# Attention scores of the first layer: three bank pairs, evenly placed maxima matmuls, and sums inverted between block transposes

## What was changed

The score tiles take banks 2 to 7 in three pairs. The third pair is the banks of the outputs (6) and of the sums (7), so an output is copied to SBUF by ScalarE as soon as it is whole, and the matmuls that write these banks wait for the tiles, and the other way round. The maxima matmuls stand at 16 places spread over all 80 of a head's stage, up to the last. The sums of a head wait for no maximum. VectorE turns the sums in blocks of 32 x 32, inverts one column of each block (16 numbers a partition), and turns them back, broadcast, into the bank.

```diff
-ST_BANK = 2
+SUM_BANK = 7
+ST_BANK, ST_SLOTS = 2, 3
...
 def sum_bank(h):
 
-    return O_BANK if h == HEADS - 1 else 0
+    return 0 if h == HEADS - 2 else SUM_BANK
+def st_bank(t):
+    return ST_BANK + 2 * (t % ST_SLOTS)
...
+    MAXIMA_AT = (0, 5, 10, 16, 21, 26, 31, 37, 42, 47, 52, 58, 63, 68, 73, 79)
+    def maxima_tile(h, j):
+        if h == 0:
+            return j % 2, j // 2
+        halves = [at % 2 for at in MAXIMA_AT]
+        return halves[j], halves[:j].count(halves[j])
...
-            bank = ST_BANK + 2 * (t % 2)
+            bank = st_bank(t)
...
-            nc.scalar.activation(o_stage[:, 0, :], ps[:, O_BANK + h % 2, :], ACT.Copy).then_inc(o_hi_done, 1)
+            nc.scalar.activation(o_stage[:, 0, :], o_raw[:], ACT.Copy).then_inc(o_hi_done, 1)
+        def output_copy(b, h):
+            if h >= 1:
+                act.wait_ge(o_done, b * HEADS + h)
+            act.wait_ge(pv_ready, b * HEADS + h + 1)
+            nc.scalar.activation(o_raw[:], ps[:, O_BANK, :], ACT.Copy).then_inc(o_copied, 1)
...
                 if h >= 1:
                     output_hi(b, h - 1)
+                output_copy(b, h)
...
-        def row_max(b, h, step):
+        def row_max(b, h, j):
+            c, step = maxima_tile(h, j)
             t, half = step // 2, step % 2
-            for c in range(2):
-                dve.wait_ge(s_ready, b * HEADS * 2 * QT + (h * QT + step) * 2 + c + 1)
-                nc.vector.tensor_reduce(half_max[:, c * QT // 2 + t, half:half + 1], ps[:, c, :], AX_X, ALU.max, negate=True
-                                        ).then_inc(max_done, 1)
+            dve.wait_ge(s_ready, b * HEADS * 2 * QT + h * 2 * QT + j + 1)
+            nc.vector.tensor_reduce(half_max[:, c * QT // 2 + t, half:half + 1], ps[:, j % 2, :], AX_X, ALU.max, negate=True
+                                    ).then_inc(max_done, 1)
...
             dve.wait_ge(sum_ready, b * HEADS + h + 1)
-            nc.vector.reciprocal(r_bc[:], ps[:, sum_bank(h), :]).then_inc(inv_done, 1)
+            r = ps[:, sum_bank(h), :]
+            nc.vector.transpose(sum_t[:].rearrange("p g c -> p (g c)"), r).then_inc(sum_turned, 1)
+            dve.wait_ge(sum_turned, b * HEADS + h + 1)
+            nc.vector.reciprocal(inv_t[:], sum_t[:, :, 0]).then_inc(inv_done, 1)
             dve.wait_ge(inv_done, b * HEADS + h + 1)
-            o = ps[:, O_BANK + h % 2, :]
-            nc.vector.tensor_tensor(o, o, r_bc[:], ALU.mult).then_inc(o_scaled, 1)
+            nc.vector.transpose(r, inv_t[:].unsqueeze(2).broadcast_to([P, BANK // 32, 32])).then_inc(inv_turned, 1)
+            dve.wait_ge(o_copied, b * HEADS + h + 1)
+            dve.wait_ge(inv_turned, b * HEADS + h + 1)
+            nc.vector.tensor_tensor(o_raw[:], o_raw[:], r, ALU.mult).then_inc(o_scaled, 1)
             if between is not None:
                 norm_stats(b + 1, *between)
             dve.wait_ge(o_hi_done, b * HEADS + h + 1)
-            nc.vector.tensor_tensor(o_stage[:, 1, :], o, o_stage[:, 0, :].bitcast(F32), ALU.subtract).then_inc(o_done, 1)
+            nc.vector.tensor_tensor(o_stage[:, 1, :], o_raw[:], o_stage[:, 0, :].bitcast(F32), ALU.subtract).then_inc(o_done, 1)
...
-        def scores(b, h, step, c):
+                        scores(b, 0, 2 * early_step(i, k) + c)
+        def scores(b, h, j):
+            c, step = maxima_tile(h, j)
             s, t, half = h % SLOTS, step // 2, step % 2
-            if step == 0 and c == 0:
+            if j == 0:
                 pe.wait_ge(qk_loaded[s], b * ((HEADS + 2 - s) // SLOTS * 64) + (h // SLOTS + 1) * 64)
-                if h >= 3:
-                    pe.wait_ge(inv_done, b * HEADS + h - 2)
-            if not (h == 0 and step == 0):
-                pe.wait_ge(max_done, b * HEADS * 2 * QT + (h * QT + step) * 2 + c - 1)
+            if not (h == 0 and j < 2):
+                pe.wait_ge(max_done, b * HEADS * 2 * QT + h * 2 * QT + j - 1)
             rows = slice(c * HD, (c + 1) * HD)
-            nc.tensor.matmul(ps[:, c, :], q_hi[rows, s, t * P:(t + 1) * P], k_hi[rows, s, half * BANK:(half + 1) * BANK],
+            nc.tensor.matmul(ps[:, j % 2, :], q_hi[rows, s, t * P:(t + 1) * P], k_hi[rows, s, half * BANK:(half + 1) * BANK],
                              start=True, stop=True).then_inc(s_ready, 1)
...
-            return nc.tensor.matmul(ps[:, ST_BANK + 2 * (t % 2) + c, :], keys, queries, start=(n == 0), stop=(n == 3))
-        def step(b, h, t, more):
-            if more:
-                scores(b, h + 1, t, 0)
+            return nc.tensor.matmul(ps[:, st_bank(t) + c, :], keys, queries, start=(n == 0), stop=(n == 3))
+        def tile_free(b, h, t):
             if t == 0:
                 pe.wait_ge(lo_loaded[h % 2], b * 4 * 64 + (h // 2 + 1) * 64)
                 pe.wait_ge(shift_in[h % 2], b * 4 * 64 + (h // 2 + 1) * 64)
-            if h == 0 and t < 2:
+            if t >= ST_SLOTS:
+                pe.wait_ge(exp_done, b * HEADS * KT + h * KT + t - ST_SLOTS + 1)
+            elif h == 0 and t < 2:
                 pe.wait_ge(qk_lo_done, b * QK_ITEMS + (14, 16)[t])
-            else:
-                pe.wait_ge(exp_done, b * HEADS * KT + h * KT + t - 1)
-            scores_turned(b, h, t, 1, 0)
-            scores_turned(b, h, t, 0, 0)
-            scores_turned(b, h, t, 1, 1)
-            scores_turned(b, h, t, 0, 1)
-            if more:
-                scores(b, h + 1, t, 1)
-                scores_turned(b, h, t, 0, 2)
-                scores_turned(b, h, t, 1, 2)
-            else:
-                scores_turned(b, h, t, 1, 2)
-                scores_turned(b, h, t, 0, 2)
-            scores_turned(b, h, t, 0, 3)
-            scores_turned(b, h, t, 1, 3).then_inc(st_ready, 1)
+            elif h >= 1 and t == 2:
+                pe.wait_ge(o_copied, b * HEADS + h)
+                if h >= 2:
+                    pe.wait_ge(o_scaled, b * HEADS + h - 1)
+        def head_scores(b, h):
+            last = h == HEADS - 1
+            count = [0, 0]
+            for i in range(8 * KT if last else 10 * KT):
+                c = i % 2
+                if not last and i in MAXIMA_AT:
+                    scores(b, h + 1, MAXIMA_AT.index(i))
+                    continue
+                t, n = divmod(count[c], 4)
+                if n == 0 and count[1 - c] <= count[c]:
+                    tile_free(b, h, t)
+                product = scores_turned(b, h, t, c, n)
+                count[c] += 1
+                if n == 3 and count[1 - c] >= count[c]:
+                    product.then_inc(st_ready, 1)
+                if last and count == [5 * 4, 5 * 4]:
+                    sums_across(b, h - 1)
 
         def sums_across(b, h):
             pe.wait_ge(acc_done, b * HEADS * ADDS + (h + 1) * ADDS)
+            if h < HEADS - 2:
+                pe.wait_ge(exp_done, b * HEADS * KT + (h + 1) * KT + 6)
             for c in range(2):
                 last = nc.tensor.matmul(ps[c * HD:(c + 1) * HD, sum_bank(h), :], ones[:],
                                         acc[:, h % 2, c * BANK:(c + 1) * BANK], start=True, stop=True)
             last.then_inc(sum_ready, 1)
 
         def values(b, h):
-            e = h % 2
-            if h >= 2:
-                pe.wait_ge(o_done, b * HEADS + h - 1)
             for k in range(KT):
-                pe.wait_ge(exp_done, b * HEADS * KT + h * KT + k + 1)
+                pe.wait_ge(exp_done, b * HEADS * KT + h * KT + max(k + 1, 6))
                 for c in range(2):
-                    last = nc.tensor.matmul(ps[c * HD:(c + 1) * HD, O_BANK + e, :], v_sb[:, k, h * HD:(h + 1) * HD],
+                    last = nc.tensor.matmul(ps[c * HD:(c + 1) * HD, O_BANK, :], v_sb[:, k, h * HD:(h + 1) * HD],
                                             pt[:, k, c * BANK:(c + 1) * BANK], start=(k == 0), stop=(k == KT - 1))
             last.then_inc(pv_ready, 1)
...
             for h in range(HEADS):
-                for t in range(KT):
-                    step(b, h, t, h < HEADS - 1)
-                    if h == HEADS - 1 and t == KT // 2:
-                        pe.wait_ge(inv_done, b * HEADS + h - 1)
-                        sums_across(b, h - 1)
+                head_scores(b, h)
                 if 1 <= h < HEADS - 1:
-                    pe.wait_ge(max_done, b * HEADS * 2 * QT + (h + 2) * 2 * QT - 1)
                     sums_across(b, h - 1)
                 values(b, h)
 
-            pe.wait_ge(inv_done, b * HEADS + HEADS - 1)
+            pe.wait_ge(o_scaled, b * HEADS + HEADS - 1)
             pe.wait_ge(o_moved, b * HEADS * 32 + 2 * 32)
             project(b, 0, range(0, 6))
...
-            pe.wait_ge(o_done, b * HEADS + HEADS - 1)
             sums_across(b, HEADS - 1)
```

More of the change, by code:

```diff
@@ L96, in layer0 @@
     o_stage = sb("o_stage", [P, 2, BANK], F32R)
-    r_bc = sb("r_bc", [P, BANK])
+    o_raw = sb("o_raw", [P, BANK])
     ones = sb("ones", [P, HD])
@@ L109, in layer0 @@
     gn = sb("gn", [P, 64])
+    sum_t = sb("sum_t", [P, BANK // 32, 32])
```

(26 more changed lines are left out.)

## The computation

```python
h = group_norm(x, gn_scale, gn_bias)                       # 32 groups
q, k, v = split(qkv_w @ h + qkv_b)                         # 8 heads of 64 channels
attn = softmax(einsum('bhcn,bhcm->bhnm', q / 8, k))        # 1024 x 1024 a head
out = einsum('bhnm,bhcm->bhcn', attn, v)
x1 = x + proj_w @ out + proj_b
# second layer: one attention of 64-channel queries and keys over x1 (not touched)
```

## The kernel as it stood

| | |
|---|---|
| median of 3 runs | 2655.91 us |
| the profiled execution | 2657.12 us, span 2655.3 us |
| granted TensorE clock, mean | 1.00 of full speed |
| TensorE matmuls | 2600.2 us busy, 98% of the span |
| VectorE | 1785.0 us, 67% |
| ScalarE | 940.7 us, 35% |
| GpSimd | 1071.6 us, 40% |
| L481, VectorE, maxima | 1024 of 687 ns |
| L323, ScalarE, exponentials | 512 of 1027 ns |
| L294, GpSimd, additions | 384 of 2379 ns, 64 of 2398 ns |
| L493, VectorE, reciprocals | 64 of 3357 ns |

### Its profile

How to read it: one execution, slowest core, us unless ns; L and a number is a source line. 1 busy time by engine, 2 the same in 40 slices (tenths; PEclk the granted TensorE clock), 3 DMA queues, 4 the chain that set the end, 5 groups by cost and what they waited for, 6 DMA issues and landing times.

```text
span 2655.3 us, 39013 instructions
## 1 busy us (share of the span) xinstructions
PE 2600.2 (98%) x13824; PEld 1816.7 (68%) x13824; DVE 1785.0 (67%) x2531; ACT 940.7 (35%) x1158; POOL 1071.6 (40%) x453
## 2 busy tenths in 40 slices
PE   6999999999999999999999999999999999999998
PEld 5665765666586567557655765675578888888887
DVE  5688479658847874885688479658665565556555
ACT  2343144225414431441343145224442343234322
POOL 0496079329805950991397079319900000000000
PEclk9999999999999999999999999999999999999999
DMA  3662554265345535543653455255343222322222
GB/s 135 183 151 76 170 138 114 88 197 141 79 145 166 127 102 174 124 100 106 192 141 87 159 139 124 88 187 119 75 157 107 71 79 69 100 76 78 72 94 79
DMA packets 149210, 319.19 MB, mean 120 GB/s; under 512 B 22992, under 2 KB 23632, under 8 KB 149072
## 3 DMA queue, kind: packets, MB, share of 16 engines
q1 hardware_dynamic: 146512, 317.09, 41.9%
q10 hardware_dynamic: 2560, 0.26, 0.1%
HBM read 176.50 MB, written 100.66 MB: 104 GB/s over the span
## 4 chain that ended last, share of the span: by engine, by line
PE 87%; issue 5%; DMA 3%; DVE 2%; ACT 1%; SPq 1%; POOL 1%; POOLq 0%; DVEq 0%; ACTq 0%
PE ps L635 15%; PE ps L676 15%; PE ps L1127 13%; PE ps L607 13%; PE ps L626 7%; PE ps L697 7%; PE ps L685 6%; PE ps L1078 4%; PE ps L1087 2%; PE ps L665 2%; PE ps L1099 2%; DMA l_k_ll<-l_k_ll 2%; PE ps L1069 1%; ACT pt L323 1%; POOL acc L294 1%
## 5 line engine op out<-in xcount | busy, mean ns | idle before, releaser
L294 POOL TENSOR_TENSOR acc<-acc,pt 128x1024 f32<-128x1024 f32 x384 | 913.4, 2379 | 30.1
L481 DVE TENSOR_REDUCE half_max<-ps 128x1 f32<-128x512 f32 x1024 | 657.0, 687 | 149.4 <-PE ps L626 149.1
L323 ACT ACTIVATE pt<-ps 128x1024 f32<-128x1024 f32 x512 | 523.3, 1027 | 361.0 <-PE ps L635 359.4
L294 POOL TENSOR_TENSOR acc<-pt 128x1024 f32<-128x1024 f32 x64 | 153.5, 2398 | 807.8 <-ACT pt L323 807.8
L626 PE MATMUL ps<-k_hi_rows,q_hi_rows 64*128 64x512 f32 x1024 | 445.4, 466 | 7.4 <-DVE half_max L481 6.5
L676 PE MATMUL ps<-pt,v_sb 128*64 128x512 f32 x2048 | 451.1, 593 | 0.0
L676 PEld LDWEIGHTS ps<-pt,v_sb 128*64 128x64 f32 x2048 | 145.7, 137 | 289.1 <-issue 267.9
L607 PE MATMUL ps<-ho,wqkv_hi 128*128 128x512 f32 x1024 | 323.3, 397 | 0.0
L635 PE MATMUL ps<-q_hi_rows,k_hi_rows 64*128 64x512 f32 x1024 | 312.0, 438 | 5.1 <-ACT pt L323 5.1
L626 PEld LDWEIGHTS ps<-k_hi_rows,q_hi_rows 64*128 64x128 f32 x1024 | 175.8, 183 | 169.7 <-DVE half_max L481 66.6
L635 PE MATMUL ps<-q_lo_rows,k_hi_rows 64*128 64x512 f32 x1024 | 268.4, 392 | 0.0
(11 more groups left out here) (108 smaller groups left out, 3719.6 us busy)
## 6 DMA issues: line engine op xcount, KB each, us to landing
k_hi_rows<-k_hi_scratch SPq DMA_DIRECT2D x128, 256.0 KB, 4.8
k_lo_rows<-k_lo_scratch SPq DMA_DIRECT2D x128, 256.0 KB, 4.4
ho<-o_stage SPq DMA_DIRECT2D x128, 256.0 KB, 3.7
x_sb<-x_scratch SPq DMA_DIRECT2D x36, 512.0 KB, 4.9
x_res<-x_scratch SPq DMA_DIRECT2D x66, 256.0 KB, 3.0
xb<-x SPq DMA_DIRECT2D x32, 512.0 KB, 5.8
q_hi_scratch<-pt SPq DMA_DIRECT2D x64, 256.0 KB, 2.6
q_lo_scratch<-pt SPq DMA_DIRECT2D x64, 256.0 KB, 3.1
```

The lines of the kernel that those rows point to most:

```text
L294: nc.gpsimd.tensor_tensor(sums, pt[:, 0, :] if j == 1 else sums, pt[:, j, :], ALU.add).then_inc(acc_done, 1)
L323: nc.scalar.activation(pt[:, t, :], ps[:, bank:bank + 2, :].rearrange("p a n -> p (a n)"), ACT.Exp).then_inc(exp_done, 1)
L481: nc.vector.tensor_reduce(half_max[:, c * QT // 2 + t, half:half + 1], ps[:, c, :], AX_X, ALU.max, negate=True).then_inc(max_done, 1)
```

## On the chip

The edit saved 0.86% of the run time.

The changed kernel takes 2634.92 us (median of 4 runs, 2633.41 to 2635.42) against 2656.76 us for the kernel before, measured beside it on the same chip (median of 4): a ratio of 0.9914, 95% interval 0.9897 to 0.9931. The gain is 21.8 us. The forecast of 2613 us was a gain of 43 us; the measured time lies 0.1 us inside the upper end of its range.

A forecast was written before the change was run, and what follows sets the result against it. In the first layer TensorE was taken as the bound, but VectorE as pacing a head's score stage. Per batch 4.35 us (heads 0 to 6) plus 1.0 (last head), times 8, gave 43 us: 2655.9 - 43 = 2613 us, range 2600 to 2635.

The forecast's parts named there:

- VectorE's maxima pace the stage: Score stage of a head: 16 maxima back to back take 10.26 us; TensorE alone would need 9.2 us.
- the sums start near 9.7 us: End of an ordinary head's score stage: sums start near 9.7 us instead of 10.46, after fourteen maxima at 9.51 us.
- 0.1 us more for gaps: Ordinary head's score stage: allowance for gaps from the coarser spacing, leaving 0.65 us gained for each of six heads.
- The sums' freedom from the last maxima: End of a head's score stage: sums have their own bank and wait for no maximum; no separate size given.
- about 1 us of the 1.7 stays: Last head of an image: scores and sums shrink from 10.1 to about 8.4 us, but GpSimd's additions leave about 1 us.
- the time of GpSimd's additions: Last head: additions end at 487.04, only 1.2 us ahead of the sums needing them, and can hardly move earlier.
- The cheaper inversion: VectorE behind the scores: frees about 2 us a head where VectorE idles anyway, so 0 us gained.
- The copy of the output on ScalarE: Ends about 1 us ahead of the third tile, which takes its bank: 0 us.
- holding the third score tile of a head: Slower case: copy queued in ScalarE holds that tile about 1 us beyond the gain; near 2678 us, slower chance 0.06.
- The third pair of banks: Last head: scores and sums wait for exponentials in two slots, 10.1 us; with three slots about 8.4 us.

## Afterwards

### Why the prediction was right in its direction and its gain twice too large

The main cause of the gain of 21.8 us is the later place of the last maxima matmuls: an ordinary head's score stage went from 10.46 to 10.15 us, in 56 heads. With the maxima matmuls put back at every fifth place alone, the stage was 10.45 us again and the kernel took 2651.3 us, 16 us more than the change. The rest comes from the last head of each image: 0.51 us each in the change, 4 us in all, and 0.78 us each, 6 us in all, with the old places. The direction was right for the reason given, but that 2634.9 us still lies within 2600 to 2635 is luck: the gain is half of the forecast.

- That VectorE's maxima pace the stage and TensorE's own time does not: borne out. Sixteen maxima took 10.26 us before and 10.4 after, back to back but for small gaps, and where the fifteenth maximum matmul starts (8.95 to 9.03 us into the head) hardly depends on its place among the 80 matmuls of the stage, 70 or 73.
- The step that failed is the end of the stage, worked out from the rule that a maximum matmul waits for the maximum two before it: "fourteen are done at 9.51 us; the sixteenth maximum matmul may then go, ... the sums start near 9.7 us", with 0.1 us more for gaps. The sums stood at 10.15 us, so a head gained 0.31 us and not 0.65 (35 us forecast over all ordinary heads, about 17 measured). The fourteenth maximum ended at 9.65 us, about what was counted with the gaps. But the sixteenth matmul started at 9.83 us, some 0.12 us later than that maximum would have let it (0.05 us pass from the end of a maximum to the start of the matmul that it holds). TensorE, in order, had been held in front of the fifteenth until 9.03 us, and the six matmuls from there took 0.80 us. And from the sixteenth matmul to the sums 0.32 us passed; with the 0.05 us that is 0.37 where 0.2 was counted. Two placements more show that both held matmuls count: with the last two at places 70 and 79 the fifteenth started at 8.97 us and the stage took 10.34 us; with 70 and 75, where the sixteenth is held as well and has four matmuls behind it, 8.95 and 10.45 us.
- The sums' freedom from the last maxima was counted as part of the gain. It gave nothing: with the old places and this freedom the stage was 10.45 us, as before.
- The last head: "about 1 us of the 1.7 stays". The score stage shrank by 1.5 us (10.24 to 8.73), but only 0.51 us was left at the image's last sums. The term that was mis-sized is the time of GpSimd's additions, held to be fixed: seven took 17.1 us before and 17.5 us after. With half of the last four additions of each image's last head left out the kernel took 2626.0 us, 8.9 less, so the wait for GpSimd costs 1 us an image. With the additions back at their old length (next point) 1.1 us stayed at the image's last sums (20.46 us from the last head's start, against 21.56 before), the forecast figure.
- What lengthened GpSimd's work was foreseen nowhere: the output now lies in SBUF, so VectorE's subtraction has both operands there. It ran 2.24 us and ended only after the addition beside it had ended, and the next addition took 2.70 us instead of 2.36. With the scaled output written to PSUM and read from there the subtraction took 0.69 us, the additions 2.37, and the kernel 2628.3 us, 6.7 less (the intervals of the two times overlap; in the trace the wait ahead of the image's last sums fell from 0.93 to 0.33 us). The Trainium skill, page "SBUF — State Buffer", section "SBUF: two separate sides", states that VectorE with two SBUF inputs and GpSimd reading SBUF take a shared pair of ports by an exclusive lock, each for a whole instruction. By that rule, the trace agrees.
- The cheaper inversion was counted as 0 us. It took 1.6 us less of VectorE a head, not the 2 us named; with one wide reciprocal in its place the kernel took 2637.5 us (2633.6 to 2638.7), no measurable difference.
- The copy of the output on ScalarE was counted as 0 us, and holding the third score tile of a head was to be the way to a slower kernel. In the head shown it ended 0.8 us into the stage, and the third tile's first matmul started at 2.3 us, so it held nothing there. It was not tried by itself.
- The third pair of banks was priced only in the last head. It has a use that the prediction did not see: with two pairs and the new places the stage took 11.54 us and the kernel 2717.8 us, since at these places the halves of two tiles overlap and the exponentials then hold TensorE. It gains an ordinary head nothing by itself, and the placement that gains, as it is written here, cannot do without it.

That the GpSimd wait and the longer additions act only at an image's end rests on the traces: in ordinary heads GpSimd still idles 0.5 us a head, and their stage was 10.14 us with the additions back at 2.37 us. That a still later fifteenth maximum matmul would gain more was not tried.

### What to carry to other kernels

Where an in-order engine is interleaved with work that waits for a slower one, the end of the stage is set by every held instruction: for each, the time at which it is let go plus the issue time of all that stands behind it; take the largest, and not only that of the last. Spread the held ones so that these sums come out alike, and where the interleaving lets the parts of two tiles overlap, give the tiles one buffer more than strict order would need. Before an operand is moved from PSUM to SBUF, look at whether GpSimd runs beside its reader: the price shows on both engines, and it is paid where the slower one ends last.

### What the runs showed of the hardware

- Matmuls of 64 rows started in pairs, 0.23 us from pair to pair (466.36 to 466.59), and from the last pair to the first 128-row matmul behind it 0.32 us passed (466.59 to 466.91), 0.09 us more. The Trainium skill, page "TensorEngine Tiling (Array Packing)", section "Key Properties", says that a change of tiling mode drains TensorE; the trace agrees, as far as a longer step shows it.
- In the changed kernel VectorE's subtraction of 128 x 512 with both operands in SBUF took 0.95 to 2.43 us beside GpSimd's additions (56 of 64), and 0.69 us where GpSimd had none under way. With the longer reciprocal ahead of it, it fell at the end of an addition and took 0.69 us in the head shown, though the addition behind it still took 2.70 us. With one operand in PSUM it took 0.69 us in the mean of 64.
- Two block transposes of 128 x 512, one of them of a broadcast column, and a reciprocal of 128 x 16 took 1.73 us together; one reciprocal of 128 x 512 took 3.3 us.
